# Low parts of streamed weights in halves on VectorE, and reordered lists of GpSimd, TensorE and VectorE

## The diff under test

VectorE makes a chunk's low part in two instructions of 1024 columns: in a step named by `steps`, the first stands ahead of the step's `multiply`, the second at the step's end. Chunks 7, 9 and 10 go to steps 6, 8 and 10 (from 5, 6 and 7). GpSimd makes the low part of chunk 2 ahead of the gathers 4 to 7; pieces 5 and 6 of the latent attention's weights go behind the gathers 11 to 15, and the gathers 14 and 15 behind the low part of chunk 11 stand ahead of pieces 5 to 8. A gather into a gate chunk's slot waits for the last gate product alone. Behind the low part of `Wq`, GpSimd waits (`nx.split`) until VectorE has made the low part of layer 1's first norm. TensorE gets seven filler products in the latent attention. The last expert of layer 1 sums the two batch entries in separate banks, and the first is collected while the second is still being summed.

```diff
+    def pieces(self, i):
+        return 2 if self.on_vector(i) else self.PIECES
-    def low(self, eng, i):
+    def low(self, eng, i, piece=None):
         self.landed(eng, i)
-        pieces = 1 if self.on_vector(i) else self.PIECES
-        for n in range(pieces):
+        pieces = self.pieces(i)
+        for n in range(pieces) if piece is None else (piece,):
...
     def fetch(self, pool, n):
-            pool.wait_ge(self.s_up, self.last[r] + 1)
+            pool.wait_ge(self.s_up if which == 1 else self.s_gate, self.last[r] + 1)
...
     def down(self, pe, n):                      # class Experts
+        split = e == E - 1
+        order = [(i, b) for b in range(NT) for i in range(2)] if split else [(i, b) for i in range(2) for b in range(NT)]
...
+            if split and (i, b, mp) == (1, 0, self.pairs - 1):
+                mm.then_inc(self.s_first, 1)
...
     def collect(self, dve, e):                  # class Experts
-        dve.wait_ge(self.stream.s_used, self.first + e + 1)
+        if e < E - 1:
+            dve.wait_ge(self.stream.s_used, self.first + e + 1)
+        else:
+            dve.wait_ge(self.s_first, 1)
...
+            if (e, b) == (E - 1, 1):
+                dve.wait_ge(self.stream.s_used, self.first + e + 1)
...
             for n in range(4):    # GpSimd's list
                 ffn0.fetch(pool, n)
+            low(2)
             for n in range(4, 8):
                 ffn0.fetch(pool, n)
-            low(2)
             low(5)
...
-            for n in range(3, 7):
+            for n in range(3, 5):
                 la.split_piece(pool, n)
             for n in range(11, 14):
                 ffn0.fetch(pool, n)
-            for n in range(7, 9):
+            low(11)
+            for n in range(14, 16):
+                ffn0.fetch(pool, n)
+            for n in range(5, 9):
                 la.split_piece(pool, n)
-            low(11)
-            for n in range(14, 19):
+            for n in range(16, 19):
                 ffn0.fetch(pool, n)
...
             W.low(pool, Stream.Q)
+            nx.split(pool)
             W.low(pool, Stream.OUT)
...
-            for half in range(2):               # TensorE's list
-                la.values(pe, 0, half)
+            la.values(pe, 0, 0)
+            S.keep_clock(pe, 1, 3)
+            la.values(pe, 0, 1)
             la.out_biases(pe)
             la.values(pe, 1, 0)
             la.turn_outputs(pe, 0)
+            S.keep_clock(pe, 5, 2)
             la.values(pe, 1, 1)
             la.output(pe, 0)
+            S.keep_clock(pe, 6, 2)
             la.turn_outputs(pe, 1)
...
-            steps = {1: 3, 2: 4, 4: 6, 5: 7, 6: 9, 7: 10, 11: 12, 12: 13, ...}    # VectorE's list
+            steps = {1: 3, 2: 4, 4: 6, 6: 7, 8: 9, 10: 10, 11: 12, 12: 13, ...}
...
+                if n in steps:
+                    W.low(dve, Stream.FFN0 + steps[n], 0)
                 if n < N0:
                     ffn0.multiply(dve, n)
...
                 if n in steps:
-                    W.low(dve, Stream.FFN0 + steps[n])
+                    W.low(dve, Stream.FFN0 + steps[n], 1)
```

More of the change, by code:

```diff
@@ L222, in ready @@
         mine = self.on_vector(i)
-        eng.wait_ge(self.s_lowv if mine else self.s_lowp, (1 if mine else self.PIECES) * sum(self.on_vector(j) == mine for j in range(i + 1)))
+        eng.wait_ge(self.s_lowv if mine else self.s_lowp, sum(self.pieces(j) for j in range(i + 1) if self.on_vector(j) == mine))
     def part(self, i, a, k, at=0, size=WIDTH):
@@ L1223, in __init__ @@
         self.hid_rows = hid // P
-        self.s_gate, self.s_prod, self.s_hi, self.s_lo, self.s_y = (c.sem(n) for n in ("gate", "prod", "hi", "lo", "y"))
+        self.s_gate, self.s_prod, self.s_hi, self.s_lo, self.s_y, self.s_first = (
+            c.sem(n) for n in ("gate", "prod", "hi", "lo", "y", "first"))
     def in_weights(self, e, wp):
@@ L1233, in product_bank, with sums @@
         return self.S.ps[:, n % 4, :]
+    def sums(self, e, b):
+        bank = self.YB[e % 2] if (e, b) != (E - 1, 1) else 0
+        return self.S.ps[:, bank, b * D:(b + 1) * D]
     def up(self, pe, n):
@@ L1255, in down @@
         pe.wait_ge(self.s_lo, n + 1)
-        for i in range(2):
+        split = e == E - 1
+        order = [(i, b) for b in range(NT) for i in range(2)] if split else [(i, b) for i in range(2) for b in range(NT)]
+        for i, b in order:
             m = 2 * mp + i
[L1258 to L1264, removed]
+            for j, (wp, ap) in enumerate(PASSES):
+                mm = pe.matmul(self.sums(e, b),
+                               self.hg[:, n % self.SLOTS, ap, i * T + b * P:i * T + (b + 1) * P],
+                               self.down_weights(e, wp)[:, m, :],
+                               start=(m == 0 and j == 0 and (split or b == 0)), stop=(m == self.hid_rows - 1 and j == 2),
+                               skip_group_check=True)
+            if split and (i, b, mp) == (1, 0, self.pairs - 1):
+                mm.then_inc(self.s_first, 1)
         if mp == self.pairs - 1:
@@ L1293, in collect @@
         for b in range(NT):
-            dve.scalar_tensor_tensor(out=S.x[:, b, :], in0=S.ps[:, self.YB[e % 2], b * D:(b + 1) * D],
+            if (e, b) == (E - 1, 1):
+                dve.wait_ge(self.stream.s_used, self.first + e + 1)
+            dve.scalar_tensor_tensor(out=S.x[:, b, :], in0=self.sums(e, b),
                                      scalar=self.gate.cw[:, b, e:e + 1], in1=S.x[:, b, :],
@@ L2334, in _ @@
                 ffn0.mark(dve, r)
-            steps = {1: 3, 2: 4, 4: 6, 5: 7, 6: 9, 7: 10, 11: 12, 12: 13, 14: 15, 15: 16, 16: 18, 17: 19, 18: 21, 19: 22}
+            steps = {1: 3, 2: 4, 4: 6, 6: 7, 8: 9, 10: 10, 11: 12, 12: 13, 14: 15, 15: 16, 16: 18, 17: 19, 18: 21, 19: 22}
             for n in range(N0 + LAG):
```

## The computation

```python
x = x + tanh(g_xattn[0]) * L0_xattn(layernorm(x), ctx, lens, ...)   # depooling
x = x + tanh(g_ffn[0])   * L0_ffn(layernorm(x), Wg, W0, W1, W2)     # experts, 256 -> 1024 -> 256
x = x + tanh(g_xattn[1]) * L1_xattn(layernorm(x), ctx, Wq, Wkv, Wout, ...)
x = x + tanh(g_ffn[1])   * L1_ffn(layernorm(x), ...)                # latent attention, then experts, 256 -> 512 -> 256

# L0_ffn
h = einsum('td,edh->eth', x, W0) + b0
g = silu(einsum('td,edh->eth', x, W1) + b1)
y = einsum('eth,ehd->etd', h * g, W2) + b2
out = einsum('te,etd->td', combine, y)      # combine: softmax of the top 2, zero elsewhere
```

## The kernel as it stood

| what | value |
|---|---|
| time, median of 3 runs | 287.81 us (285.4 to 289.33) |
| the profiled execution: time, span of its slowest core (4) | 289.1 us, 287.2 us |
| spans of the eight cores | 278.2 to 287.2 us |
| busy: PE, DVE, ACT, POOL | 260.0, 187.3, 114.3, 152.8 us |
| VectorE low part, 128x2048, x18 | shortest 2.27, mean 2.85, longest 5.48 us |
| GpSimd low part, 128x512, x80 | median 1.04, mean 1.12, longest 3.09 us |
| L617 x2 on VectorE in the norm at 207 us | 0.73 us |
| PE waits in L1116, for VectorE L1191 and for GpSimd L217 | 3.9 us in 2 waits, 2.5 us in 1 |

### Its profile

One profiled execution on the slowest core, in us unless ns is written; L12 is line 12 of the kernel. 1 busy time (PEld: TensorE's weight loads), 2 busy tenths in 40 slices (PEclk: granted clock), 3 DMA queues, 4 the chain that ended last, 5 costly groups with the idle time before them and its releaser, 6 DMA issues. The chain is left out here.

```text
span 287.2 us, 6350 instructions; the slowest of 8 cores (278.2 to 287.2 us)
## 1 busy us (share of the span) xinstructions
PE 260.0 (91%) x2642; PEld 211.5 (74%) x2642; DVE 187.3 (65%) x376; ACT 114.3 (40%) x262; POOL 152.8 (53%) x170
## 2 busy tenths in 40 slices
PE   3999799699969989999999869899999789999993
PEld 2888357589958657899999548696665557888882
DVE  4855899865997494688994457445738943744343
ACT  2635153224423422444433532623232837554550
POOL 3380514898999880499979920545049990000000
PEclk9999999989999997999999999999989959999998
DMA  6995396965600596398896999200400000000001
GB/s 159 311 289 126 112 312 203 377 172 199 234 8 2 167 284 283 108 318 272 288 323 177 304 298 313 102 0 3 146 3 0 2 2 0 2 0 2 0 2 37
DMA packets 15121, 42.63 MB, mean 148 GB/s; under 512 B 1838, under 2 KB 8934, under 8 KB 11510
## 3 DMA queue, kind: packets, MB, share of 16 engines
q0 software_dynamic: 3456, 25.17, 25.8%
q1 hardware_dynamic: 11340, 16.93, 19.6%
q10 hardware_dynamic: 298, 0.14, 0.2%
HBM read 41.97 MB, written 0.26 MB: 147 GB/s over the span
## 5 line engine op out<-in xcount | busy, mean ns | idle before, releaser
L217 POOL TENSOR_TENSOR g_ws_lows<-g_ws_raw 128x512 bf16<-128x512 f32 x80 | 87.1, 1122 | 25.5 <-DVE g_sh_zt L644 14.3
L217 DVE TENSOR_TENSOR g_ws_lows<-g_ws_raw 128x2048 bf16<-128x2048 f32 x18 | 51.3, 2850 | 0.0
L195 POOL DMA_INDIRECT g_ws_raw<-in_L_ffn_W,g_ws_idx x24 | 31.6, 1317 | 36.8 <-PE banks L1094 11.5
L1094 PE MATMUL banks<-e_ztr,g_ws_raw 128*128 128x256 bf16 (+6 forms) x512 | 48.1, 248 | 0.0
L1094 PEld LDWEIGHTS banks<-e_ztr,g_ws_raw 128*128 128x128 bf16 x512 | 43.5, 155 | 1.4 <-issue 0.2
L1160 ACT ACTIVATE g_e_acted<-banks,g_eb_col 128x256 f32<-128x256 f32 (+6 forms) x64 | 19.7, 379 | 39.8 <-PE banks L1094 39.8
L1185 DVE SCALAR_TENSOR_TENSOR banks<-banks,g_eb_col,g_e_acted 128x256 f32<-128x256 f32 (+6 forms) x64 | 19.6, 366 | 23.1 <-PE banks L1094 23.1
L1116 PE MATMUL banks<-g_ws_raw,g_e_hg 128*128 128x256 bf16 (+5 forms) x176 | 26.8, 279 | 4.1 <-DVE g_e_hg L1191 3.9
L1094 PE MATMUL banks<-e_ztr,g_ws_lows 128*128 128x256 bf16 (+6 forms) x256 | 26.9, 243 | 0.0
L1284 DVE TENSOR_TENSOR g_e_hg<-banks,g_e_hg 128x512 bf16<-128x512 f32 x16 | 11.1, 691 | 21.6 <-ACT g_e_hg L1279 21.5
L1116 PEld LDWEIGHTS banks<-g_ws_raw,g_e_hg 128*128 128x128 bf16 (+5 forms) x176 | 17.1, 104 | 10.4 <-DVE g_e_hg L1191 4.6
(11 more groups left out here) (329 smaller groups left out, 460.8 us busy)
## 6 DMA issues: line engine op xcount, KB each, us to landing
g_ws_raw<-in_L_ffn_w SPq DMA_DIRECT2D x16, 512.0 KB, 10.0
g_ws_raw<-in_L_xattn_Wkv SPq DMA_DIRECT2D x4, 1024.0 KB, 13.5
g_ws_raw<-in_L_xattn_Wq SPq DMA_DIRECT2D x1, 1024.0 KB, 7.1
g_ws_raw<-in_L_xattn_Wout SPq DMA_DIRECT2D x1, 1024.0 KB, 9.4
dp_ctx<-in_ctx SPq DMA_DIRECT2D x1, 512.0 KB, 5.3
g_ws_raw<-in_L_ffn_W,g_ws_idx POOLq DMA_INDIRECT x24, 8.6
g_sh_x<-in_x SPq DMA_DIRECT2D x1, 256.0 KB, 2.9
dp_win<-in_L_xattn_W_in SPq DMA_DIRECT2D x1, 256.0 KB, 5.9
```

The costliest lines, as they stand in the source:

```text
L195: pool.indirect_dma_start(out=self.raw[:, i % self.SLOTS, :], out_offset=None, in_=self.tables[which], in_offset=bass.IndirectOffsetOnAxis ...
L217: eng.tensor_tensor(self.lows[:, i % self.SLOTS, cols], self.raw[:, i % self.SLOTS, cols], self.tops(i)[:, cols], ALU.subtract).then_inc(s ...
L1094: mm = pe.matmul(self.S.ps[:, bank, i * cap:(i + 1) * cap], self.stream.part(chunk, wp, KD)[:, k, m:HID0:self.TILES], self.ztr[:, r % 2, a ...
```

## On the chip

The kernel now needs 0.54% more time.

| | before | changed |
|---|---|---|
| time, median (runs) | 288.09 us (21) | 289.67 us (21) |
| ratio to before | | 1.0054, 95% interval 1.0032 to 1.0076 |
| mean span of a core (executions with a record of each core: 18 and 17) | 283.6 us | 283.6 us |
| mean span of the slowest of the eight | 286.8 us | 287.4 us |

The kernel is slower by half a per cent. The ratio and the two rows of spans leave out executions in which cores ran markedly longer at a lower clock; the 18 of the kernel before were timed beside the experiments. The mean core has not moved; the time is that of the slowest core, whose span is 0.6 us longer in these executions.

The account below looks back on a forecast made before the run. TensorE was taken to bound the kernel where the change acts. Terms 3.7 + 1.8 - 0.8 + 1.5 + 0.8 + 0.4 = 7.4 us, of which 6.5 us was taken off: 281.3 us, range 277.5 to 285.5 us.

Parts of the forecast that it names:

- The low part of chunk 2 ahead of the gathers: Layer 0's experts: GpSimd making it before four gathers returns most of a 2.50 us stall plus 1.6 us slowed products: 3.7 us.
- The stall of 2.70 us in step 6: Layer 0's experts: TensorE's wait for a VectorE low part of 5.34 us; chunk 7 later and in halves gains 1.8 us.
- The constants beside chunk 10's low part: Layer 0's experts: that low part moves into the constants' step, where TensorE already waits 1.2 us: minus 0.8 us.
- GpSimd kept out of the norm: Second norm: GpSimd waits it out; its two outputs took 2.40 us against 0.73 us in the next norm: plus 1.5 us.
- The filler products: Latent attention, granted clock 0.50: seven filler products should hold the clock part of the time: plus 0.8 us.
- The last collection: Kernel's end: the last collection of two takes 0.87 us, and its first half leaves the end: plus 0.4 us.
- What comes back as new waits: VectorE's and GpSimd's lists keep meeting, so some gain returns: 6.5 us taken off the time, from a sum of 7.4.
- halves that stand behind GpSimd's runs at 3 us each: Rival: halves ahead of products delay several steps, eat all gain, leave 286 us; no own chance (within 2%: 0.41).

## Looking back

### Why the prediction was wrong

The main cause: GpSimd and VectorE hold each other up where both work between tensors in SBUF, and the change for the most part only moved their meetings. It took away one that cost TensorE 2.9 us and made one that costs 3.5 us, wait and fallen clock together. (Step n is TensorE's stretch from the start of `up(n)` to that of `up(n + 1)`; all stage lengths are medians over the eight cores of a profiled execution.) In the changed kernel VectorE's second half of the low part of chunk 16 started 0.02 us behind a GpSimd run of four low parts and took 5.10 us in place of 1.21; TensorE waited 2.05 us, its clock fell to 1.2 GHz for 3.4 us on 7 of 8 cores, and step 16 took 8.1 us in place of 4.6. With GpSimd made to wait for that half the step took 4.6 us again, and the stretch of layer 0's experts to `up(20)` was 2.5 us shorter. With VectorE's low parts whole again the step was 4.6 us too; with GpSimd's old order it stayed at 8.2 us. So it was the halves, in two ways. They held GpSimd up less (three gathers ahead of the run took 3.8 us in place of 5.8), so its run began with step 16 or up to 0.6 us ahead of it, and not 1.7 us behind its start as in the kernel before. And the second half started with that run, where a whole low part, in the same place on three cores, had started 0.9 us ahead of it and was not held up.

The Trainium skill's page "SBUF — State Buffer", section "Who interferes with whom", has VectorE's second SBUF port shared with GpSimd: an instruction of VectorE with two SBUF inputs contends with one of GpSimd that reads SBUF, and whichever comes second stands until the other's instruction is over. This trace agrees that they contend and that the order decides (5.10 us for the half that came second, 2.28 us, as undisturbed, for the whole low part that came first), and VectorE's operations on PSUM banks beside such a run were not stretched (0.88 us for two at 75.68 us, as elsewhere). It does not agree on the length: the half stood behind all four GpSimd instructions of the run, not behind one.

Point by point, in us of gain:

- The low part of chunk 2 ahead of the gathers, forecast 3.7: measured 0.7, and 0.3 when that move alone was taken back; by the mean over all profiled cores of the kernels with either order, 1.0. This is the step that failed first, "should return most of 2.50 + 1.6 us". The prediction asked whether the chunk was there in time, not what VectorE did in those 4 us. GpSimd's run stretched its small operations on the slot weights (0.95, 0.97 and 2.02 us against 0.23, 0.17 and 0.36), and TensorE waited 0.9 and 1.0 us for VectorE instead, with the clock falling behind it on 6 of 8 cores. With the low part put between the gathers, the run hit VectorE's next operations, 6.68 us against 2.39.
- The stall of 2.70 us in step 6, forecast 1.8: measured 2.9 (7.1 to 4.2 us). The mechanism was right. Making chunk 7's low part one step later did most of it, as with whole low parts in the same later step that stall was gone too, though the step behind it then took 1.1 us more.
- The constants beside chunk 10's low part, forecast -0.8: measured 0.0. On core 4 the scaling of two constant rows took 0.35 us each in place of 1.10 and 1.13, as no GpSimd run lay over them. The median hides a spread: on three of the eight cores a run did stretch the constants, and TensorE waited 2.4 to 2.6 us; the mean of the two steps is 13.5 us against 12.6. With GpSimd's old order their median was 3.1 us longer.
- GpSimd kept out of the norm, forecast 1.5: measured 1.6. The norm's two outputs took 0.73 us in place of 2.40.
- The filler products, forecast 0.8: measured -0.6, of the wrong sign. They came too late: the clock fell in the same stretch, to 0.50 for 6.8 us on most cores, with and without them, and the last four, at 0.43 us each, ran in it ahead of products on the path. With the seven taken out the stretch was 0.7 us shorter.
- The last collection, forecast 0.4: measured 0.4.
- What comes back as new waits: the prediction took off 0.9 us, for all. The meeting in step 16 alone gave back 3.5 us, and one of the same kind in step 18 another 0.8 us. This is the step that decided. The prediction had named it, as halves that stand behind GpSimd's runs at 3 us each, but as a rival with a time of 286 us and not as a term of its sum.

These add to 0.7 + 2.9 + 0.0 + 1.6 - 0.6 + 0.4 - 3.5 - 0.8 = 0.7 us of gain on a typical core, from one execution of each kernel. The spans of the cores say 0.0 to 0.3 us (mean 283.6 us in both, median 283.8 and 283.5). The time is that of the slowest core and is 1.6 us longer; in the executions with a record of each core that core's span is 0.6 us longer. What makes it longer was not isolated. The changed kernel's cores spent 7.2 us each at half clock in layer 0's experts, against 4.7 us before, and the falls do not come on the same cores; that this widens the spread is argued, not shown.

### What to carry to other kernels

Where VectorE and GpSimd both work from SBUF to SBUF, set their instructions in one common list in time: a gain on one is only a gain if the run that it moves lands on nothing of the other. Where two must meet, look at which starts first: 0.9 us ahead of the run cost VectorE nothing, 0.02 us behind it cost 3.9 us. Splitting a long instruction lets the other engine through and so moves everything that it does afterwards; look for what its next run meets. And if the time is that of the slowest of eight cores, compare stage lengths over all cores first, since one fall of the clock is worth more than most edits.

### What the runs showed of the hardware

- A VectorE half of 128x1024 that starts within a run of four GpSimd low parts can stand until the whole run is over, and then ends 1.1 us behind it (124.68 + 5.10 against 128.69 us). It can also get in between two low parts: the half at 61.67 us took 1.47 us, and the GpSimd low part behind it 2.02 us in place of 1.03. In the changed kernel 64 halves started within a low part that had others of its run behind it; 28 stood until the run was over and 36 got in. What decides is open.
- Small operations of 128x2 to 128x64 did get in, at about one in 1.0 us, the length of one GpSimd low part, and GpSimd's run was not longer for it (4.03 us). One of 128x148 did not: 4.59 us against 0.30.
- Descriptor work of GpSimd is held up as well: in the kernel before a gather took 2.82 us beside a whole low part of VectorE (at 125.92 us), against 0.94 us alone.
- The granted clock was 1.0, 0.81 or 0.50, and at 0.50 in stretches of about 3.4, 6.8, 10.2 or 20.5 us. The one of 20.5 us began each time in the cross attention, at 178.8 to 184.1 us, on a single core (TensorE was busy for 20.0 of 20.6 us in the one of the changed kernel), and added some 10 us to that core. It came in three of the eight profiled executions; what starts it is open.
